# Three bf16 parts in place of one f32 factor in a grouped edge sum, and the work of two queues apart in the dense stage ahead of it

## The chip, the cores and the metric

The kernel runs on one core of a Trainium2 chip. The metric is the device time of one launch in microseconds (us). Before the change it was 4467.27 us, the median of three runs (4464.16 to 4471.73). The profile is of one further execution of 4458.33 us. The engines are named as in the profile: PE (TensorE matmul; PEld are its weight loads), DVE (VectorE), ACT (ScalarE), POOL (GpSimd), SP (the engine that only issues DMAs).

## The reference

Two graph layers with residual and layer norm stand behind each other, over N = 12500 nodes with 128 features and 200000 edges (`src`, `dst`, sorted by `dst`):

```
x = layernorm(x + L0(x, edge_index))
x = layernorm(x + L1(x, edge_index, edge_weight))

L0, dense part:  z = relu(layernorm(combined @ W1 + b1));  return z @ W2 + b2
L1:  row, col = edge_index[0], edge_index[1]
     deg = segment_sum(edge_weight, row);  deg = where(deg < 0.5, deg + 1, deg)
     h = relu(x @ W.T + b)
     out = segment_sum((edge_weight / deg[row])[:, None] * h[col], row)
```

L0's `combined` are four weighted sums over the edges (views) after batch norm and relu. L1 multiplies a node's row of `h` by an edge's weight and adds it up at the other end of the edge.

## The kernel before

The program is a row of stages with a barrier of all engines between them. Layer 0 (node table, sorting of the edges, the four weighted sums, statistics) takes the first 2690 us and isn't touched. Two stages matter here.

**The dense stage** (2690 to 3105 us, lines 1876 to 2214) goes over 25 quads of 512 nodes. For quad q, SP loads the four transposed views (`a_again`, 1 MB, L1920) and the rows of x (`x_again`, L1924), ACT turns the views into `view` (L2078), PE multiplies them by W1 into `pz` (L2010), DVE norms z, PE multiplies by W2 into `py` (L2034), DVE adds x, norms, and stores x1, and a last matmul gives `h1`, the rows of `h` for layer 1. The biases of x (`b2`) are added to the loaded x by POOL (`add_bias`, L1976). Engine bodies are software pipelines: in its body q PE, DVE and ACT do z of quad q, y of quad q-1 and h1 of quad q-2; ACT makes the view of quad q+1 there. SP's body q is a fixed list: load views and x of quad q, store x1 and h1 of quad q-3, and store gathered rows (`store_early`). All loads and stores wait in that order on one instruction stream.

POOL also gathers, in this stage, the first rows that layer 1 needs: the first 5 quads of `h1` are stored a second time (`h1_low`), and from quad 7 on POOL gathers 4 tiles of 128 rows for each of 3 buckets per quad (`gather_early`, L1985, 12 indirect DMAs a quad, 196 in all) into 6 rooms. In body q SP waits for the three buckets gathered in POOL's turn q-1 and writes them to `early_rows` (L1951). A room is gathered into again when its store has landed.

**Layer 1** (3105 to 4457 us, lines 2216 to 2703) goes over 49 buckets of 256 nodes, each in 4 steps r. A step n = (q, r) holds on PE: `pick_rows` (L2508: 8 f32 matmuls; 4 windows with 2 blocks of 128 rows each, a 0/1 matrix `pick` picks the rows of the static slots out of `held`), `sum_dense` (L2529: 12 matmuls), `spread_nodes` of step n+1 (L2497: 4 bf16 matmuls), `sum_windows` (L2541: 8 matmuls). DVE, in the same step: `spread_weights` of step n+1 (L2618), `match` of step n+1 (L2630, makes `pick` from what `spread_nodes` left in PSUM), and `unpack` of the next bucket's step r; after r = 0 of each bucket it also does `sum_up` of the bucket before (L2644 to L2666) and `unpack_windows` (L2582 to L2591). ACT copies the picked rows out of PSUM (`take_rows`, L2467) and makes the windows' weights (`weigh_windows`). POOL gathers 20 tiles a bucket (L2415), one bucket ahead. Before the first bucket SP loads `held` in 16 pieces (L2374), which PE awaits at once. An f32 matmul shows as two MATMUL records, a bf16 matmul as one.

Of the kernel before, what the change touches and what calls it, by code (L numbers as in the profile page):

```python
# [4 lines left out]
P = 128  # L5
F = 128
# [96 lines left out]
def resnorm_gnn(nc, x, src, dst, edge_weight, W_ft, b_ft, W_conv, b_conv, velocity_factor,  # L103
# [48 lines left out]
    with top:  # L152
# [1618 lines left out]
        with ExitStack() as both:  # L1771
# [100 lines left out]
            with ExitStack() as ctx:  # L1872
# [41 lines left out]
                def _(sp):  # L1914
                    def load(q):
                        if missing(q):
# [4 lines left out]
                            .then_inc(loaded[q.h], 16)  # L1921
                        after(sp, y_dev, q.c - 1)
# [32 lines left out]
                    def body(q):  # L1955
                        load(q)
                        store(x1_rows, x1, x1_ready, x1_stored, q.back(3))
                        store(h1_table, h1, h1_ready, h1_stored, q.back(3))
                        store_low(q.back(3))
                        store_early(q)  # L1960

                    quads(sp, body)
# [7 lines left out]
                def _(pool):  # L1970
                    def add_bias(q):
                        if missing(q):
                            return
                        pool.wait_ge(x_loaded[q.h], landed(q))
                        for t, k, n in stretches(q):
                            last = nc.gpsimd.tensor_tensor(  # L1976
                                x_in[q.h][0:n, t:t + k, :], x_in[q.h][0:n, t:t + k, :],
                                b2_all[0:n, :].unsqueeze(1).to_broadcast([n, k, F]), ALU.add)
                        last.then_inc(x_biased, 1)

# [10 lines left out]
                    for c in range(NQ):  # L1991
                        add_bias(Quad(c, c % 2))
                        if c == EARLY_AT:
                            for h in range(2):
                                pool.wait_ge(low_stored[h], 16 * ((LOW_QUADS + 1 - h) // 2))
                        if c >= EARLY_AT:
                            for b in range(EACH_QUAD * (c - EARLY_AT),
                                           min(EACH_QUAD * (c - EARLY_AT + 1), NB)):
                                gather_early(b)
# [131 lines left out]
                def _(dve):  # L2131
# [43 lines left out]
                    def norm_y(q):  # L2175
                        if missing(q):
                            return
                        chain = Chain(dve, y_step, STEPS * q.c)
                        dve.wait_ge(y_summed, q.c + 1)
# [12 lines left out]
                    def add_h1(q):  # L2192
# [5 lines left out]
                        if isinstance(q.c, int) and 2 <= q.c < LOW_QUADS + 2:  # L2198
                            dve.wait_ge(low_stored[q.h], 16 * (q.c // 2))
# [14 lines left out]
        with nc.If(is_grouped()):  # L2214

            with ExitStack() as ctx:
# [25 lines left out]
                pick = [tensor(ctx, f"g_pick{e}", [P, PW, BLOCKS, P]) for e in range(2)]  # L2242
# [31 lines left out]
                held_in = sem(ctx, "g_held_in")  # L2274
# [66 lines left out]
                def _(sp):  # L2341
# [30 lines left out]
                    def load_held(w):  # L2372
                        at = sp.value_load(win_at[0:1, w:w + 1], min_val=0, max_val=N - BLOCKS * P)
                        sp.dma_start(held[:, w, :, :], h1_table[bass.ds(at, BLOCKS * P), :]  # L2374
                                     .rearrange("(t p) f -> p t f", p=P)).then_inc(held_in, 16)
# [48 lines left out]
                def _(act):  # L2424
# [62 lines left out]
                def _(pe):  # L2487
# [13 lines left out]
                    def pick_rows(q, r, j):  # L2501

                        n, e = step(q, r), even(q, r)
                        if j == 0:
                            pe.wait_ge(pick_ready, n + 1)
                            after(pe, copied, n - 1)
                        for i in range(BLOCKS):
                            last = nc.tensor.matmul(pw[e][:, j, :], pick[e][:, j, i, :],  # L2508
                                                    held[:, r * PW + j, i, :],
                                                    start=(i == 0), stop=(i == BLOCKS - 1))  # L2510
# [48 lines left out]
                    pe.wait_ge(held_in, 16 * BLOCKED)  # L2559
# [3 lines left out]
                def _(dve):  # L2563
# [134 lines left out]
                    for r in range(PARTS):  # L2698
                        unpack(Quad(0, 0), r)
                    for i in range(3):  # L2700
# [328 lines left out]
```

## Time and profile before

| what | us |
|---|---|
| median of 3 runs | 4467.27 |
| profiled execution | 4458.33 |
| its span, first to last instruction | 4456.7 |
| PE busy (share of the span) | 3481.9 (78%) |
| DVE, ACT, POOL busy | 3335.2 (75%), 2588.8 (58%), 2938.4 (66%) |
| mean granted clock of TensorE (1 is full) | 0.895 |

The page's strip of the span in 40 slices of 111 us shows where each engine is full:

```profile
PE   6467677777777777089898826776899999999998
DVE  2888888888888888888888875555566767767766
ACT  3455555555555555167777713333677777777776
POOL 3577777777777777176676610675677777777775
```

The dense stage is in slices 25 to 28, layer 1 in slices 29 to 40. A busy share is in tenths; 9 is 90% or more.

### The profile page before, as it was taken

What the parts mean: (1) busy time and instruction counts of PE and PEld (TensorE: products, weight loads), DVE (VectorE), ACT (ScalarE), POOL (GpSimd) and SP (SyncE); (2) the same over time, 40 slices, a digit from 0 to 9 for tenths busy, and PEclk for the clock granted to TensorE, in tenths of its full rate; (3) what the DMA queues carried; (4) which work ended last, traced back from release to release, by engine and by line L of the source; (5) the groups of instructions that cost most, each with busy time, mean ns of one, the idle gap of its engine ahead of it and who ended that gap; (6) DMA issues with size and microseconds to landing.
All of it is one profiled execution on the core that took longest, in us unless ns stands there. A gap on an engine that the chain in (4) does not pass through costs nothing. (4 is left out here: it accounts for less than half of the span.)

```text
span 4456.7 us, 106142 instructions
## 1 busy us (share of the span) xinstructions
PE 3481.9 (78%) x26695; PEld 3062.6 (69%) x26695; DVE 3335.2 (75%) x9767; ACT 2588.8 (58%) x6421; POOL 2938.4 (66%) x3003
## 2 busy tenths in 40 slices
PE   6467677777777777089898826776899999999998
PEld 4355555555555555088888825665899999999998
DVE  2888888888888888888888875555566767767766
ACT  3455555555555555167777713333677777777776
POOL 3577777777777777176676610675677777777775
PEclk9688888888888888599999968998999999999999
DMA  5334344444344444178888893665333333333332
GB/s 149 98 106 109 106 110 111 106 110 110 107 110 107 110 110 111 27 193 205 202 206 203 205 275 103 194 203 158 81 71 71 72 69 70 69 69 72 72 69 52
DMA packets 593524, 533.10 MB, mean 120 GB/s; under 512 B 330741, under 2 KB 488001, under 8 KB 593447
## 3 DMA queue, kind: packets, MB, share of 16 engines
q1 hardware_dynamic: 454310, 302.03, 24.3%
q0 software_dynamic: 95728, 195.53, 19.1%
q10 hardware_dynamic: 43409, 34.66, 2.4%
q8 instruction: 31, 0.51, 0.0%
q14 instruction: 46, 0.38, 0.0%
HBM read 348.87 MB, written 183.04 MB: 119 GB/s over the span
## 5 line engine op out<-in xcount | busy, mean ns | idle before, releaser
L838 POOL DMA_INDIRECT w_src_row<-node_table,w_at_src x1099 | 1107.3, 1008 | 340.0 <-issue 272.5
L2415 POOL DMA_INDIRECT edge_room<-h_table,g_at_dst x980 | 931.5, 950 | 387.0 <-issue 314.8
L1550 PE MATMUL w_pw<-w_weighed,w_row_in 128*128 128x224 f32 x3140 | 628.4, 357 | 173.3 <-ACT w_weighed L1517 109.3
L1550 PEld LDWEIGHTS w_pw<-w_weighed,w_row_in 128*128 128x128 f32 x3140 | 582.6, 191 | 218.9 <-DMA w_row_in<-gathered 103.9
L1563 POOL DMA_INDIRECT w_row_in<-node_table,w_at_late x471 | 484.3, 1028 | 255.3 <-issue 194.6
L949 PE MATMUL w_pr<-ident_b,w_slots 128*56 128x128 bf16 x1570 | 165.3, 244 | 500.1 <-ACT w_apart L891 460.9
L2630 DVE TENSOR_TENSOR g_pick<-g_sp,g_node_f 128x1024 f32<-128x1024 f32 x196 | 239.5, 1222 | 355.8 <-PE g_sp L2497 277.2
L949 PEld LDWEIGHTS w_pr<-ident_b,w_slots 128*56 128x56 bf16 x1570 | 107.1, 117 | 565.3 <-ACT w_apart L891 480.4
L2529 PE MATMUL g_ps<-edge_room,g_same 128*128 128x129 f32 x3920 | 470.7, 275 | 0.0
L1517 ACT ACTIVATE w_weighed<-w_put,aberr_room 128x56 f32<-128x56 f32 x1570 | 398.3, 329 | 107.6 <-DVE w_put L1483 95.4
L2529 PEld LDWEIGHTS g_ps<-edge_room,g_same 128*128 128x128 f32 x3920 | 454.3, 192 | 0.0
L2508 PE MATMUL g_pw<-g_held,g_pick 128*128 128x128 f32 x3136 | 388.8, 278 | 38.1 <-DMA g_held<-h_table 21.2
L2618 DVE TENSOR_SCALAR g_same<-g_iota_f,g_lo,g_record 128x256 f32<-128x256 f32 x1176 | 410.7, 417 | 7.9 <-DVE g_lo L2608 7.9
L985 PE MATMUL w_rec<-w_vals,w_hot_f 128*49 128x112 f32 x3140 | 412.2, 298 | 1.9 <-issue 1.9
L2508 PEld LDWEIGHTS g_pw<-g_held,g_pick 128*128 128x128 f32 x3136 | 367.3, 193 | 47.3 <-DVE g_pick L2630 25.8
L1490 DVE TENSOR_TENSOR w_weighed<-w_put,aberr_room 128x280 f32<-128x280 f32 x942 | 368.0, 446 | 41.3
L985 PEld LDWEIGHTS w_rec<-w_vals,w_hot_f 128*49 128x49 f32 x3140 | 376.5, 148 | 28.4 <-issue 17.8
L2541 PE MATMUL g_ps<-edge_room,g_win_same 128*128 128x129 f32 x3136 | 392.9, 278 | 0.0
L891 ACT ACTIVATE w_apart<-w_pr,w_neg_p 56x640 bf16<-56x640 f32 (+1 forms) x471 | 338.1, 718 | 50.5 <-PE w_pr L959 17.1
L2541 PEld LDWEIGHTS g_ps<-edge_room,g_win_same 128*128 128x128 f32 x3136 | 365.7, 192 | 0.0
L868 ACT COPY w_at_src<-src_i 128x7 int32 (+1 forms) x157 | 30.8, 196 | 552.8 <-DMA w_src_row<-node_table,w_at_src 519.8
L2441 ACT ACTIVATE g_win_same<-src_hi,g_win_record 128x256 f32<-128x256 bf16 x784 | 334.2, 496 | 9.9
(314 smaller groups left out, 6785.1 us busy)
## 6 DMA issues: line engine op xcount, KB each, us to landing
gathered<-w_src_row SPq DMA_DIRECT2D x157, 462.0 KB
w_row_in<-gathered SPq DMA_DIRECT2D x157, 462.0 KB
aggT<-w_total SPq DMA_DIRECT2D x157, 224.0 KB
aggT<-w_zeros ACTq DMA_DIRECT2D x157, 159.5 KB
a_in<-aggT SPq DMA_DIRECT2D x50, 500.0 KB
a_again<-aggT SPq DMA_DIRECT2D x24, 1024.0 KB
w_src_row<-node_table,w_at_src POOLq DMA_INDIRECT x1099
edge_room<-h_table,g_at_dst POOLq DMA_INDIRECT x980, 2.6
```

Source lines behind the costliest of these rows:

```text
L838: pool.indirect_dma_start(src_row[q.h][:, k, :], None, node_table, bass.IndirectOffsetOnAxis(ap=at_src[q.h][:, k:k + 1], axis=0),).then_in ...
L891: nc.scalar.activation(apart[0:rows_, 0:width], pr[0:rows_, 0:width], ACT.Abs, bias=neg_p[0:rows_, 0:1]).then_inc(seen, 1)
L985: last = nc.tensor.matmul(rec[0:NB, :, :], hot_f[q.h][:, t, :], vals[q.h][:, :, t, :], start=(t == 0), stop=(t == SPT - 1))
L1490: last = nc.vector.tensor_tensor(weighed[b % 4][:, :, v, :], put[b % 4][:, :, :], aberr[:, v, here].unsqueeze(2).to_broadcast([P, TPU, WIN ...
L1517: last = nc.scalar.activation(weighed[b % 4][:, k, v, :], put[b % 4][:, k, :], ACT.Copy, scale=aberr[:, v, bass.ds(u * TPU + k, 1)])
L1550: last = nc.tensor.matmul(pw[b % 4][:, :, :], row_in[s][:, b % 2 * TPU + k, 0:F], weighed[b % 4][:, k, :, :], start=(k == 0), stop=(k == T ...
L1563: pool.indirect_dma_start(row_in[s][:, EARLY + a, :], None, node_table, bass.IndirectOffsetOnAxis(ap=at_late[s][:, a:a + 1], axis=0),).the ...
L2415: pool.indirect_dma_start(h_row[r][:, j, 0:F], None, h1_table, bass.IndirectOffsetOnAxis(ap=at_dst[r][:, j:j + 1], axis=0),).then_inc(rows ...
L2508: last = nc.tensor.matmul(pw[e][:, j, :], pick[e][:, j, i, :], held[:, r * PW + j, i, :], start=(i == 0), stop=(i == BLOCKS - 1))
L2529: last = nc.tensor.matmul(ps[q.h][t][:, :], same[r][:, j, t * P:(t + 1) * P], rows_of(q, r, j), start=(r == 0 and j == 0), stop=False, ski ...
L2541: last = nc.tensor.matmul(ps[q.h][t][:, :], win_same[e][:, j, t * P:(t + 1) * P], win_row[e][:, j, :], start=False, stop=(r == PARTS - 1 a ...
L2618: last = nc.vector.tensor_scalar(same[r][:, j, :], iota_f[:, :], lo[r][:, j:j + 1], record[r][:, j, 1:2], ALU.is_equal, ALU.mult)
```

## The change

In the dense stage SP's load of the views is taken out of `load` and runs one quad ahead (`load_views` of quad q+1 in body q, that of quad 0 ahead of the loop). The bias of x goes from POOL to DVE, to the head of `norm_y`. POOL's program of this stage is then the 196 gathers alone, behind a wait for the stores of `h1_low`. `add_h1` waits for those stores in its loop form too.

In layer 1 `held` is split into three bf16 tensors, before the buckets: ACT rounds it to bf16 (part 0), DVE subtracts that from `held`, ACT rounds the rest (part 1), DVE subtracts, ACT rounds (part 2). This goes over the four steps' slices of `held` one after the other, and each slice has a semaphore of its own for its four loads. `pick` becomes bf16, and each of the 8 f32 matmuls of `pick_rows` becomes three bf16 matmuls added up in PSUM.

```
-                    def load(q):
+                    def load_views(q):
                         after(sp, view_ready, q.c - 1)
                         sp.dma_start(a_in[q.h]...)
+                    def load_x(q):
                         after(sp, y_dev, q.c - 1)
...
                     def body(q):
-                        load(q)
+                        load_views(q.back(-1))
+                        load_x(q)
...
-                    for c in range(NQ):
-                        add_bias(Quad(c, c % 2))
-                        if c == EARLY_AT:
-                            for h in range(2):
-                                pool.wait_ge(low_stored[h], 16 * ((LOW_QUADS + 1 - h) // 2))
-                        if c >= EARLY_AT:
-                            for b in range(EACH_QUAD * (c - EARLY_AT), ...):
-                                gather_early(b)
+                    for h in range(2):
+                        pool.wait_ge(low_stored[h], 16 * ((LOW_QUADS + 1 - h) // 2))
+                    for b in range(NB):
+                        gather_early(b)
...
                     def norm_y(q):
+                        dve.wait_ge(x_loaded[q.h], landed(q))
+                        for t, k, n in stretches(q):
+                            last = nc.vector.tensor_tensor(x_in..., x_in..., b2_all..., ALU.add)
...
-                pick = [tensor(ctx, f"g_pick{e}", [P, PW, BLOCKS, P]) for e in range(2)]
+                held_part = [tensor(ctx, f"g_held_part{i}", [P, BLOCKED, BLOCKS, F], BF16) for i in range(3)]
+                pick = [tensor(ctx, f"g_pick{e}", [P, PW, BLOCKS, P], BF16) for e in range(2)]
...
+                    def part_of(r, i):
+                        at = slice(r * PW, (r + 1) * PW)
+                        if i == 0:
+                            act.wait_ge(held_in[r], 16 * PW)
+                        else:
+                            act.wait_ge(rest_ready, 2 * r + i)
+                        nc.scalar.copy(held_part[i][:, at, :, :], held[:, at, :, :])\
+                            .then_inc(part_ready[i], 1)
                     weigh_windows(Quad(0, 0), 0)
+                    for r in range(PARTS):
+                        for i in range(3):
+                            part_of(r, i)
                     buckets(act, body)
...
+                            if isinstance(q.c, int) and q.c == 0:
+                                pe.wait_ge(part_ready[2], r + 1)
                         for i in range(BLOCKS):
+                            for k in range(3):
-                            last = nc.tensor.matmul(pw[e][:, j, :], pick[e][:, j, i, :], held[:, r * PW + j, i, :], ...)
+                                last = nc.tensor.matmul(pw[e][:, j, :], pick[e][:, j, i, :], held_part[k][:, r * PW + j, i, :], ...)
...
                     match(Quad(0, 0), 0)
+                    for r in range(PARTS):
+                        for i in range(2):
+                            rest_of(r, i)
                     buckets(dve, body)
```

POOL in the dense stage, before (`x_again` is the loaded x, `early_room` a room of gathered rows):

```order
L1969 UNCONDITIONAL_BRANCH
L1976 ISA
L1976 TENSOR_TENSOR x_again<-x_again,b_all 128x512 x8
L1985 DMA early_room<-h_low,pre_at 128x128 x12
L1976 TENSOR_TENSOR x_again<-x_again,b_all 128x512
```

and now, to the end of the stage:

```order
L1575 UNCONDITIONAL_BRANCH
L162 ISA
L1975 UNCONDITIONAL_BRANCH
L1981 DMA early_room<-h_low,pre_at 128x128 x196
L1872 UNCONDITIONAL_BRANCH
```

A bias stood ahead of every 12 gathers; now nothing stands between them.

DVE at the start of layer 1, before (the last two rows are the first of the bucket loop):

```order
L2618 TENSOR_SCALAR g_same<-g_iota_f,g_lo,g_record 128x256 x6
L2630 TENSOR_TENSOR g_pick<-g_sp,g_node_f 128x1024
L2618 TENSOR_SCALAR g_same<-g_iota_f,g_lo,g_record 128x256 x6
L2630 TENSOR_TENSOR g_pick<-g_sp,g_node_f 128x1024
L2602 TENSOR_SCALAR g_code_i<-g_record 128x6
```

and ACT at the same place now (`g_held_part` are the bf16 parts; the copy to `edge_room` is `take_rows` of the first step):

```order
L2434 ACTIVATE src_lo<-g_iota_f,g_neg_lo 128x256 x4
L2438 ACTIVATE src_hi<-src_lo,g_one_c 128x1024
L2443 ACTIVATE g_win_same<-src_hi,g_win_record 128x256 x4
L2487 CAST g_held_part<-g_held 128x1024 x12
L2469 COPY edge_room<-g_pw 128x4x128
```

All 12 roundings stand ahead of ACT's first `take_rows`; in the same way 8 subtractions (L2722) stand on DVE between the first two rows' `g_pick` and the second `g_same`.

## Rows read from the trace of the kernel before

**Rows 1.** Two stretches: start:end and length, busy us of each engine, clock, DMA.

```profile
2806.00:3075.00 269.00, 205.48 (x1110) 178.82 (x1107) 144.34 (x500) 94.67 (x163) 205.54 (x211) 0.91 0.64 203
3200.00:3800.00 600.00, 591.65 (x5382) 586.10 (x5381) 422.77 (x1459) 453.48 (x919) 425.92 (x449) 1.00 0.32 70
```

**Rows 2.** The page's chain that ended last, by line.

```profile
PE g_ps L2529 9%; PE g_pw L2508 6%; PE g_ps L2541 5%; DVE g_same L2618 2%; DVE g_pick L2630 1%; PE g_sp L2497 1%; DVE w L2653 1%; DVE g_win_code L2582 0%; DVE g_ystat L2660 0%; DVE g_ymom L2664 0%; DVE g_low L2644 0%; DVE g_degree L2648 0%; DVE g_win_from L2588 0%; DVE g_degree L2651 0%; DVEq L40 0%
```

**Rows 3.** Timeline of PE, layer 1: start, us, engine line op, count, [idle before].

```profile
3523.57 2.05 PE L2508 MATMUL g_pw<-g_held,g_pick 128*128 128x128 f32 x16 [0.48 <-DVE g_pick L2630]
3530.21 1.95 PE L2508 MATMUL g_pw<-g_held,g_pick 128*128 128x128 f32 x16
...
3550.21 2.05 PE L2508 MATMUL g_pw<-g_held,g_pick 128*128 128x128 f32 x16 [0.25 <-DVE g_pick L2630]
```

**Rows 4.** Timeline of all engines through steps r = 0 and 1 of a bucket.

```profile
3567.85 0.39 PE L2497 MATMUL g_sp<-ident_b,g_in_win 128*128 128x128 bf16 x4
...
3568.07 2.00 PE L2541 MATMUL g_ps<-edge_room,g_win_same 128*128 128x129 f32 x16
3568.27 1.23 DVE L2630 TENSOR_TENSOR g_pick<-g_sp,g_node_f 128x1024 f32<-128x1024 f32 x1 [2.01 <-PE g_sp L2497]
...
3569.91 1.95 PE L2508 MATMUL g_pw<-g_held,g_pick 128*128 128x128 f32 x16
...
3571.70 2.40 PE L2529 MATMUL g_ps<-edge_room,g_same 128*128 128x129 f32 x20
...
3575.82 1.21 DVE L2630 TENSOR_TENSOR g_pick<-g_sp,g_node_f 128x1024 f32<-128x1024 f32 x1
...
3578.28 0.94 POOL L2415 DMA_INDIRECT edge_room<-h_table,g_at_dst  x1 [1.56 <-DVE g_at_dst L2604]
```

**Rows 5.** Groups by line and shape: busy us, mean ns of one, idle before.

```profile
L2508 PE MATMUL g_pw<-g_held,g_pick 128*128 128x128 f32 x3136 | 388.8, 278 | 38.1 <-DMA g_held<-h_table 21.2 <-DVE g_pick L2630 16.8
...
L2436 ACT ACTIVATE src_hi<-src_lo,g_one_c 128x1024 bf16<-128x1024 bf16 x196 | 225.1, 1148 | 6.4
...
L1985 POOL DMA_INDIRECT early_room<-h_low,pre_at x196 | 186.1, 950 | 58.1 <-issue 56.2 <-DMA h_low<-h 1.1
...
L2497 PEld LDWEIGHTS g_sp<-ident_b,g_in_win 128*128 128x128 bf16 x784 | 60.4, 98 | 11.9 <-DVE g_in_win L2591 9.4
```

**Rows 6.** Timeline at the start of layer 1.

```profile
3114.32 17.83 SPq L2374 DMA_DIRECT2D g_held<-h_table  x16
...
3133.86 3.78 PE L2508 MATMUL g_pw<-g_held,g_pick 128*128 128x128 f32 x16 [21.23 <-DMA g_held<-h_table]
...
3141.02 2.00 PE L2541 MATMUL g_ps<-edge_room,g_win_same 128*128 128x129 f32 x16
```

**Rows 7.** One tile, x, 2806 to 3075 us: ns min/median/max, first and last start.

```profile
L2182 DVE TENSOR_TENSOR y<-py,x_again x16: 672/675/685, 2812.0 to 3064.6; 128x512 f32<-128x512 f32 x16
...
L1976 POOL TENSOR_TENSOR x_again<-x_again,b_all x16: 1263/1272/1285, 2821.7 to 3070.0; 128x512 f32<-128x512 f32 x16
```

**Rows 8.** One line, the early gathers, in the same columns.

```profile
L1985 POOL DMA_INDIRECT early_room<-h_low,pre_at x196: 940/944/1189, 2806.7 to 3075.1; - x196
```

**Rows 9.** Timelines of SP, of ACT and of PE in the dense stage.

```profile
2853.58 4.11 SPq L1951 DMA_DIRECT2D early_rows<-early_room  x3
2857.88 0.57 SPq L1920 DMA_DIRECT2D a_again<-aggT  x1
...
2865.73 2.92 ACT L2078 ACTIVATE view<-a_again,bn_bias_c,bn_scale_c 128x512 f32<-128x512 f32 x4 [5.03 <-DMA a_again<-aggT]
...
2799.05 7.17 PE L2010 MATMUL pz<-w,view 128*128 128x256 f32 x32 [1.77 <-ACT view L2078]
2812.85 7.17 PE L2010 MATMUL pz<-w,view 128*128 128x256 f32 x32 [1.73 <-ACT view L2078]
...
3079.55 3.72 PE L2010 MATMUL pz<-w,view 128*128 128x256 f32 x16 [1.82 <-ACT view L2078]
```

**Rows 10.** The page's DMA issues: the last number is us to landing.

```profile
edge_room<-h_table,g_at_dst POOLq DMA_INDIRECT x980, 2.6
```

More of the change, by code:

```diff
@@ L1921, in load @@
                             .then_inc(loaded[q.h], 16)
+                    def load_x(q):
+                        if missing(q):
+                            return
                         after(sp, y_dev, q.c - 1)
@@ L1970, in _ @@
                 def _(pool):
[L1971 to L1979, printed above, removed]
                     def gather_early(b):
@@ L2178, in norm_y @@
                         chain = Chain(dve, y_step, STEPS * q.c)
+                        dve.wait_ge(x_loaded[q.h], landed(q))
+                        for t, k, n in stretches(q):
+                            last = nc.vector.tensor_tensor(
+                                x_in[q.h][0:n, t:t + k, :], x_in[q.h][0:n, t:t + k, :],
+                                b2_all[0:n, :].unsqueeze(1).to_broadcast([n, k, F]), ALU.add)
+                        last.then_inc(x_biased, 1)
                         dve.wait_ge(y_summed, q.c + 1)
@@ L2197, in add_h1 @@
                             dve.wait_ge(h1_stored[q.h], landed(q.back(2)))
-                        if isinstance(q.c, int) and 2 <= q.c < LOW_QUADS + 2:
+                        if not isinstance(q.c, int):
+                            dve.wait_ge(low_stored[q.h], 16 * ((LOW_QUADS + 1 - q.h) // 2))
+                        elif 2 <= q.c < LOW_QUADS + 2:
                             dve.wait_ge(low_stored[q.h], 16 * (q.c // 2))
@@ L2273, in resnorm_gnn @@
                         "result_ready"))
-                held_in = sem(ctx, "g_held_in")
+                held_in = [sem(ctx, f"g_held_in{r}") for r in range(PARTS)]
+                part_ready = [sem(ctx, f"g_held_part_ready{i}") for i in range(3)]
+                rest_ready = sem(ctx, "g_held_rest_ready")
                 early_in = [sem(ctx, f"g_early_in{h}") for h in range(2)]
@@ L2506, in pick_rows @@
                             after(pe, copied, n - 1)
+                            if isinstance(q.c, int) and q.c == 0:
+                                pe.wait_ge(part_ready[2], r + 1)
                         for i in range(BLOCKS):
-                            last = nc.tensor.matmul(pw[e][:, j, :], pick[e][:, j, i, :],
-                                                    held[:, r * PW + j, i, :],
-                                                    start=(i == 0), stop=(i == BLOCKS - 1))
+                            for k in range(3):
+                                last = nc.tensor.matmul(pw[e][:, j, :], pick[e][:, j, i, :],
+                                                        held_part[k][:, r * PW + j, i, :],
+                                                        start=(i == 0 and k == 0),
+                                                        stop=(i == BLOCKS - 1 and k == 2))
                         if j == PW - 1:
@@ L2699, in _, with rest_of @@
                         unpack(Quad(0, 0), r)
+                    def rest_of(r, i):
+                        at = slice(r * PW, (r + 1) * PW)
+                        dve.wait_ge(part_ready[i], r + 1)
+                        nc.vector.tensor_tensor(held[:, at, :, :], held[:, at, :, :],
+                                                held_part[i][:, at, :, :], ALU.subtract)\
+                            .then_inc(rest_ready, 1)
                     for i in range(3):
```

6 lines of the change are left out of this document (2 added, 4 removed).

## The prediction, before the result was known

> **What bounds the kernel now.** I read the strip of 40 slices first, then the chain that ended last, then two stretches by engine, and last the timelines of the two stages that the change touches. In layer 1 PE is the bound: it is busy 591.65 of 600 us at a granted clock of 1.00 (2.4 GHz), while DVE has 423, ACT 453 and POOL 426 [rows 1], and the chain that ended last runs over PE's lines L2529, L2508 and L2541 [rows 2]. In the dense stage no engine is full by its busy time. There POOL has 205.5 of 269 us and PE 205.5 [rows 1], but POOL's gathers have 56.2 us of issue time between them [rows 5], which is time it can't use otherwise. With it POOL is full, and SP's fixed list couples that to PE: SP stores three gathered buckets for 4.11 us and only then issues the next load of views at 2857.88; ACT idles 5.03 us for that load and starts the view at 2865.73 [rows 9].
>
> **Part 1: the picks on PE.** In the bucket shown, PE's pick starts at 3569.91 and the next group at 3571.70 [rows 4]. So 8 f32 matmuls, 16 records, take 1.79 us, 0.112 each. Four bf16 matmuls of the same 128x128 shape, each with its own weight load, take from 3567.85 to 3568.07 [rows 4]: 0.22 us, 0.055 each. The new pick is 24 of these, 1.32 us. It saves 0.47 us a step.
>
> A step is now 1.79 (pick), 24 records of sum_dense at the same 0.112 (2.68), 0.22 (spread) and 3568.07 to 3569.91 (windows, 1.84), together 6.53. But not every step can give 0.47. PE waits for DVE once a bucket, 0.48 and 0.25 us in two neighbours [rows 3], 16.8 us in all [rows 5]. This is the third pick of a bucket, and its cause is DVE's chain after r = 0: match of r = 1 starts at 3568.27, then come unpack, sum_up of the bucket before, unpack_windows, six spread_weights, and match of r = 2 ends at 3575.82 + 1.21 = 3577.03 [rows 4]. That is 9.18 us after the spread that released it (3567.85). PE needs 2.06 to its next pick and 6.53 for the step, 8.59, so it is 0.59 early (0.48 of it recorded as idle); with a step of 6.06 it would be 1.06 early. The chain on DVE isn't shortened by the change: match reads the same f32 from PSUM and writes as many elements. That step therefore gives nothing, and a bucket gives 3 x 0.47 = 1.41, from 26.64 (3523.57 to 3550.21, [rows 3]) to 25.2. Over 49 buckets that is **69 us**.
>
> Who is late next? POOL waits 1.56 us once a bucket for DVE's at_dst [rows 4]; 1.41 of that goes, so POOL is nearly full but a bucket ahead, and doesn't hold PE. ACT's part of a step isn't touched. If the DVE chain were no limit, all 196 steps would gain: 92 us, the upper end. The lower end of the saving is below zero and stands under the rivals, since the trace shows bf16 pairs of this shape only four at a time.
>
> **Part 2: splitting held, once.** SP issues 16 loads in 17.83 us from 3114.32, 1.11 each; PE starts 3133.86 - 3132.15 = 1.7 us after the last issue [rows 6]. The first four are issued by 3118.8 and so landed by 3120.5. A slice is 3 roundings and 2 subtractions of 128x1024 in turn. The nearest rows are ACT's 128x1024 at 1148 ns [rows 5] and DVE's match of 128x1024 at 1.22 us [rows 4]: 3.45 + 2.44 = 5.9, and 6.3 with four hand-overs of 0.1 (between an engine's end and the next one's start; the gap before match, 0.2, is the largest I would expect). PE's first pick can then start near 3127, 7 us earlier than now, but that is worth nothing: all 12 roundings stand on ACT ahead of its first take_rows, and sum_windows of step 0 waits for that. Four slices end at 3120.5 + 25.2 = 3145.7, take_rows adds 0.6 and some hand-over, so sum_windows starts near 3146.5 instead of 3141.02 [rows 6]: 5.5 late. PE idles some 13 us before it and starts again slow, as its first pick of layer 1 does now (3.78 us for what later takes 1.95 to 2.05, [rows 3, 6]); today that price is paid once, and the new slow start falls on sum_windows and the next pick: 1.8 more. DVE's 8 subtractions end with ACT, and POOL's gathers of bucket 1 start as much later, but have a bucket of lead. I take **8 us** lost; the bounds are 4 (ACT and DVE hand over at once) and 15 (hand-overs of 0.4 each, 5 us more).
>
> **Part 3: the dense stage.** POOL's 196 gathers run from 2806.7 to 3075.1 [rows 8], 268.4 us for 195 starts. By their own rows they need 186.1 + 56.2 = 242.3, 1.24 each [rows 5]; the 26 us between are the biases (1272 ns each, [rows 7]) and waits for x. Without these a quad's 12 gathers take 14.9 us. PE's quads from number 8 to 24 take (3079.55 - 2812.85) / 16 = 16.67 each, while the pace just before the gathers is 13.8 (2799.05 to 2812.85) [rows 9]. Three things change together. POOL's turn has no bias. The views of quad q+1 are issued in SP's body q, behind the stores of body q-1, a whole quad sooner. x's load no longer stands between the gathers.
>
> The slowest of what is left is POOL. The last quad's views (24) are issued once SP has stored the 15th group of gathers: 2806.7 + 15 x 14.9 = 3030.2, landed by 3032.8 (2.6 us, [rows 10]). 0.3 later they are issued, 7.9 later they have landed (2857.88 to 2865.73), the view takes 2.9, and pz of quad 24 starts near 3043.9 instead of 3079.55 [rows 9]: **36 us** sooner. PE's own pace of 13.8 would allow 2812.85 + 16 x 13.8 = 3033.7, so 46 is the upper end. The tail behind that pz stays as it is; POOL ends at about 3050, and x1 of quad 21, which DVE's norm of quad 23 needs stored, is stored behind the 16th group, some 2 us before it is needed.
>
> The bias on DVE is a 128x512 add; its nearest row is y, 675 ns [rows 7], and POOL's own 1272 bounds it above. DVE has 269 - 144 us free there [rows 1], and the add stands in the time in which DVE waits for PE's next pz, so I cost it at nothing. If that cover were gone, 25 quads would give 17 us back. The lower end of the part is zero gain, if the loads, now closer together, land later.
>
> **The sum.** 69 + 36 - 8 = 97 us off the profiled execution: 4458.33 to 4361. The median of the runs lies 8.9 above the profiled one; off 4467.27 the same 97 leave **4371**.
>
> **Rivals.** *The dense stage doesn't get shorter* (SP's stores or the loads' landing set the quads). For it: the loads are late in most quads now, and each 1 MB load shares the DMA engines (busy 0.64) with gathers and stores [rows 1]. Against it: the loads get a whole quad more lead. 69 - 8 = 61 off: 4406.
>
> *All four steps gain*, if DVE's chain gives way, say because a bf16 pick is written faster. For it: two matches stand in that chain. Against it: the input stays f32 in PSUM. 92 + 36 - 8 = 120 off: 4347.
>
> *The weight loads stop hiding.* Slower than before: 24 short products need 24 loads of `pick`, three times as many as there are blocks, and nothing long stands beside them. A bf16 load of this shape lasts 98 ns [rows 5]. If a load and its product took 98 ns a pair, a pick would cost 2.35 instead of 1.79, +0.56 in three steps of a bucket (the fourth hides it in DVE's chain): +82, and with -36 and +8 the time is 4521. It decides from 82 ns a pair on, where 147 steps lose what the dense stage gives (28 net). Against it stand the four pairs at 55 ns, also behind f32 groups; for it, that four could draw on loads made ahead and 24 not.
>
> The Trainium skill ("TensorE: Matmul & The Clock Gate", section "Back-to-back issue gap") speaks for this rival: in a sustained stream of load and matmul pairs it gives about 81 ns a pair at 128 columns, and calls some 56 ns the gap of a matmul by itself. By 81 a pick takes 1.94, the steps lose 22 us, and the time would be 4461, within 0.2% of before. The runs of four pairs here side with 56, and no run here has more than four.
>
> **How the numbers follow.** Forecast 0.70, all four steps 0.08, dense stage unchanged 0.13, loads at or near 98 ns 0.04, loads near 82 ns 0.05. The first three are faster. What a measurement of this kernel can tell from no change is about 0.2%, 9 us. So faster 0.91, same 0.05, slower 0.04. The forecast's own spread comes from 4 to 15 for the split, 20 to 46 for the dense stage and a few us in the steps: 4355 to 4395. The range takes in both milder rivals and leaves out the loads: 4342 to 4415.
>
> **What would show it.** PE's picks: 24 records in 1.3 us, plain steps near 6.06, the third pick of a bucket still about 7.1 behind the second with more than 0.9 us of idle put down to g_pick, buckets of 25.2. sum_windows of step 0 starts some 25 us after the first slice of `held` has landed. POOL's early gathers in one run of about 243 us, quads of 15 us, and few waits of ACT for the views. It would be wrong if picks take over 1.9 us, if POOL and not DVE is who PE waits for in layer 1, or if the quads still take over 16 us.

## The result, and the profile after

| | us | runs |
|---|---|---|
| before, median | 4466.73 (4464.16 to 4471.73) | 4 |
| changed kernel, median | 4368.12 (4357.09 to 4370.33) | 4 |
| ratio, with 95% interval | 0.9773 (0.9754 to 0.9792) | |
| forecast | 4371, range 4342 to 4415 | |
| profiled execution of the changed kernel | 4370.33, span 4368.7 | 1 |

The forecast took 97 us off; the medians differ by 98.6. Set beside each other, the two traces give the account by stage (each stretch is measured inside its own trace, so that a shift ahead of it doesn't count):

| stretch | before | after | difference | forecast |
|---|---|---|---|---|
| start to the first pz of the dense stage (layer 0, not touched) | 2695.62 | 2705.90 | +10.3 | 0 |
| pz of quad 0 to pz of quad 24 | 383.9 | 346.3 | -37.6 | -36 |
| pz of quad 24 to the first memset of layer 1 | 28.2 | 30.4 | +2.2 | 0 |
| that memset to the first pick of step 1 | 35.1 | 40.3 | +5.2 | +8 |
| from there to the end (49 buckets) | 1313.9 | 1245.8 | -68.1 | -69 |

The column adds up to the 88.0 us between the spans. The 10.3 us of layer 0 are taken as no part of the change: its code is the same, the profiled execution of before (4458.33) lay below all its other runs, and over all traces of this case the line ranges from 2695.6 to 2732.5. Without it the other four lines come to -98.3, next to the 98.6 between the medians.

First the picks. This is the timeline of all engines in the kernel after, one bucket of layer 1, in the columns of [rows 3, 4]: L2526 is now the pick, L2548 sum_dense, L2512 the spread, L2560 sum_windows, L2648 DVE's match.

```profile
3499.98 0.39 PE L2512 MATMUL g_sp<-ident_b,g_in_win 128*128 128x128 bf16 x4
...
3500.41 1.22 DVE L2648 TENSOR_TENSOR g_pick<-g_sp,g_node_f 128x1024 bf16<-128x1024 f32 x1 [2.16 <-PE g_sp L2512]
...
3502.05 1.50 PE L2526 MATMUL g_pw<-g_held_part,g_pick 128*128 128x128 bf16 x24
...
3503.39 2.45 PE L2548 MATMUL g_ps<-edge_room,g_same 128*128 128x129 f32 x20
...
3506.12 0.39 PE L2512 MATMUL g_sp<-ident_b,g_in_win 128*128 128x128 bf16 x4
...
3507.66 1.21 DVE L2648 TENSOR_TENSOR g_pick<-g_sp,g_node_f 128x1024 bf16<-128x1024 f32 x1
...
3508.93 1.51 PE L2526 MATMUL g_pw<-g_held_part,g_pick 128*128 128x128 bf16 x24 [0.58 <-DVE g_pick L2648]
...
3515.08 1.50 PE L2526 MATMUL g_pw<-g_held_part,g_pick 128*128 128x128 bf16 x24
...
3521.22 1.50 PE L2526 MATMUL g_pw<-g_held_part,g_pick 128*128 128x128 bf16 x24
```

24 bf16 products take 3503.39 - 3502.05 = 1.34 us, 0.056 each, no more than the groups of four took before: their weight loads add nothing. A plain step is 3521.22 - 3515.08 = 6.14, where it was 6.53. The third pick of the bucket still waits for DVE and starts 6.88 behind the second. Four neighbouring buckets are 25.43, 25.25, 25.53 and 25.31 long.

The groups of layer 1, in the columns of [rows 5]:

```profile
L2526 PE MATMUL g_pw<-g_held_part,g_pick 128*128 128x128 bf16 x4704 | 296.7, 220 | 38.4 <-DVE g_pick L2648 28.5 <-ACT g_held_part L2487 9.8
...
L2548 PE MATMUL g_ps<-edge_room,g_same 128*128 128x129 f32 x3920 | 481.5, 278 | 0.0
...
L2648 DVE TENSOR_TENSOR g_pick<-g_sp,g_node_f 128x1024 bf16<-128x1024 f32 x196 | 239.5, 1222 | 261.3 <-PE g_sp L2512 243.1 <-issue 18.2
...
L2487 ACT CAST g_held_part<-g_held 128x1024 bf16<-128x1024 f32 x12 | 12.2, 1042 | 10.5 <-DVE g_held L2722 10.5
```

PE's wait for DVE's pick grew from 16.8 us [rows 5] to 28.5: a part of what the shorter pick gives is waited away once a bucket. For the rows that POOL gathers PE doesn't wait at all (the 0.0 of L2548). The match takes the same 1222 ns with a bf16 output.

The stretches by engine, in the columns of [rows 1]: the dense stage while the gathers run (a little shorter than the stretch of before), and the same 600 us of layer 1.

```profile
2815.00:3060.00 245.00, 201.23 (x1157) 176.29 (x1155) 161.80 (x552) 100.22 (x173) 185.52 (x194) 0.97 0.71 220
3200.00:3800.00 600.00, 585.28 (x6432) 578.66 (x6432) 448.69 (x1538) 480.05 (x973) 451.73 (x474) 1.00 0.35 74
```

In layer 1 POOL went from 426 to 452 us, for 474 gathers at 0.95. With the 0.30 that lies between two gathers in a row, that is 474 x 1.25 = 593 of 600: POOL is full to within some 7 us.

The dense stage, by PE's pz, SP's loads and ACT's views (columns of [rows 9]), and by the early gathers (columns of [rows 8]):

```profile
2821.23 7.17 PE L2001 MATMUL pz<-w,view 128*128 128x256 f32 x32 [1.72 <-ACT view L2069]
2835.17 7.17 PE L2001 MATMUL pz<-w,view 128*128 128x256 f32 x32 [1.87 <-ACT view L2069]
...
2918.55 8.86 PE L2001 MATMUL pz<-w,view 128*128 128x256 f32 x32 [1.83 <-ACT view L2069]
2934.13 7.17 PE L2001 MATMUL pz<-w,view 128*128 128x256 f32 x32 [1.82 <-ACT view L2069]
2948.41 8.86 PE L2001 MATMUL pz<-w,view 128*128 128x256 f32 x32 [2.21 <-ACT view L2069]
...
3052.23 3.72 PE L2001 MATMUL pz<-w,view 128*128 128x256 f32 x16 [0.65 <-ACT view L2069]
```

SP's loads of the views 10 and 24, and ACT's view of quad 22:

```profile
2832.32 0.58 SPq L1920 DMA_DIRECT2D a_again<-aggT  x1
...
3044.28 0.56 SPq L1920 DMA_DIRECT2D a_again<-aggT  x1
```

```profile
3021.11 2.93 ACT L2069 ACTIVATE view<-a_again,bn_bias_c,bn_scale_c 128x512 f32<-128x512 f32 x4 [1.34 <-DMA a_again<-aggT]
```

The early gathers:

```profile
L1981 POOL DMA_INDIRECT early_room<-h_low,pre_at x196: 941/947/1222, 2815.5 to 3061.4; - x196
```

The gathers run in one piece, 245.9 us for 195 starts, 1.26 each. The first seven quads beside them go at PE's own 13.9, the last nine at (3052.23 - 2918.55) / 9 = 14.85. SP issues the loads of the views every (3044.28 - 2832.32) / 14 = 15.1 us, the pace of 12 gathers. Until quad 16 PE lives off the quad of lead that the views have; in quads 17, 19, 20 and 22 ACT waits 0.36 to 1.34 us for the load. Four of the last nine have a pz of 8.86 instead of 7.17 us. The granted clock of two neighbouring quads (columns as above):

```profile
2918.00:2934.00 16.00, 13.18 (x68) 11.35 (x68) 9.89 (x33) 6.37 (x12) 12.04 (x14) 0.89 0.72 223
2934.00:2949.00 15.00, 12.15 (x71) 10.74 (x72) 10.31 (x34) 6.41 (x11) 11.43 (x12) 1.00 0.72 219
```

A part of the first ran at 1.2 GHz, the second all at 2.4. PE's idle time ahead of the two was the same, 1.83 and 1.82, so what it did just before doesn't tell them apart. Of the 16 pz from quad 8 to quad 23 ten were slow before the change and four after it, and the granted clock of the stretch rose from 0.91 [rows 1] to 0.97; the forecast has no term for that, and no run shows its share of the gain.

The start of layer 1, in the columns of [rows 6]; the slices of held are L2487 on ACT and L2722 on DVE:

```profile
3089.26 17.84 SPq L2376 DMA_DIRECT2D g_held<-h_table  x16
...
3096.00 1.03 ACT L2487 CAST g_held_part<-g_held 128x1024 bf16<-128x1024 f32 x1
...
3101.88 2.72 PE L2526 MATMUL g_pw<-g_held_part,g_pick 128*128 128x128 bf16 x24 [9.85 <-ACT g_held_part L2487]
...
3118.64 0.58 ACT L2469 COPY edge_room<-g_pw 128x512 f32<-128x512 f32 x1
...
3119.36 3.78 PE L2560 MATMUL g_ps<-edge_room,g_win_same 128*128 128x129 f32 x16 [10.78 <-ACT edge_room L2469]
```

PE's first pick comes 12.6 us after SP began the loads, where it came 19.5 after [rows 6]; then PE stands for 10.78 us, because take_rows (3118.64) stands on ACT behind all twelve roundings. sum_windows (L2560) starts 30.1 us after the loads began instead of 26.7, and starts slow: 3.78 us for what takes 2.00 later.

### The profile page after: what moved, and what is told of

Its sections match the earlier page's. It is cut to its first block and busy times, and to the rows that moved or that the text cites. A ratio compares the mean times of both kernels' runs of the same rounds, so it can differ in the third digit from the quotient of the medians.

```text
span 4368.7 us, 109313 instructions
## 1 busy us (share of the span) xinstructions
PE 3386.5 (78%) x28263; PEld 2966.8 (68%) x28263; DVE 3365.1 (77%) x9801; ACT 2602.2 (60%) x6433; POOL 2912.2 (67%) x2977
## 5 line engine op out<-in xcount | busy, mean ns | idle before, releaser
L2548 PE MATMUL g_ps<-edge_room,g_same 128*128 128x129 f32 x3920 | 481.5, 278 | 0.0
L2548 PEld LDWEIGHTS g_ps<-edge_room,g_same 128*128 128x128 f32 x3920 | 454.3, 192 | 0.0
L2648 DVE TENSOR_TENSOR g_pick<-g_sp,g_node_f 128x1024 bf16<-128x1024 f32 x196 | 239.5, 1222 | 261.3 <-PE g_sp L2512 243.1
L2560 PE MATMUL g_ps<-edge_room,g_win_same 128*128 128x129 f32 x3136 | 394.6, 279 | 10.8 <-ACT edge_room L2469 10.8
L1981 POOL DMA_INDIRECT early_room<-h_low,pre_at x196 | 187.4, 956 | 284.9 <-DMA h_low<-h 225.5
L2560 PEld LDWEIGHTS g_ps<-edge_room,g_win_same 128*128 128x128 f32 x3136 | 367.3, 192 | 10.9 <-issue 10.9
L2434 ACT ACTIVATE src_lo<-g_iota_f,g_neg_lo 128x256 bf16<-128x256 f32 x784 | 334.0, 500 | 12.5 <-DVE g_in_win L2609 12.5
```

The costliest lines, as they stand in the source:

```text
L2548: last = nc.tensor.matmul(ps[q.h][t][:, :], same[r][:, j, t * P:(t + 1) * P], rows_of(q, r, j), start=(r == 0 and j == 0), stop=False, ski ...
L2560: last = nc.tensor.matmul(ps[q.h][t][:, :], win_same[e][:, j, t * P:(t + 1) * P], win_row[e][:, j, :], start=False, stop=(r == PARTS - 1 a ...
```

## The experiments

Ratios are to the kernel before on the same chip, whose median was 4485.85 (7 runs), 4486.33 (13) and 4479.72 (11) in the three sessions. Differences in us are between medians of one session, or, against the changed kernel, between ratios (0.001 is 4.5 us). Where an expectation names a time, it counts from the 4467 of the first measurement; the bases here are 13 to 19 us higher, so differences are compared. The diffs are shortened; those of the dense stage leave out the wait of add_h1 that goes with the views.

**The dense stage alone.** Layer 1 as before, the dense stage as changed:

```diff
 # layer 1: before
-def load(q):          # SP: views and x of quad q
+def load_views(q): ...
+def load_x(q): ...
-def add_bias(q): ...  # POOL
+# norm_y, DVE: x_again + b_all
```

> Layer 1 as before, only the dense stage changed. Account of the prediction, with the sizes the trace of after shows: pz of quad 0 to pz of quad 24 takes about 346 us instead of 384, layer 1 is unchanged (bucket 26.8 us), so the time is 36 to 40 us under before: 4427 to 4431. Rival (the two parts help each other, the dense part alone gives less than 20): over 4447.

Measured: 4448.59, ratio 0.9919 (0.9900 to 0.9938), 37 us less, as expected. pz of quad 0 to pz of quad 24: 345.7 us, as in the changed kernel.

**Layer 1 alone.** The other half:

```diff
 # dense stage: before
+held_part = three bf16 parts; part_of (ACT), rest_of (DVE)
-matmul(pw, lhsT=pick f32, rhs=held f32)
+for k in range(3): matmul(pw, pick bf16, held_part[k])
```

> The dense stage as before, only layer 1 changed. Account: 68 us gained in the buckets, 5 lost at the start, so 60 to 65 under before: 4402 to 4407, buckets of 25.4 us. Rival (the buckets gain less without the dense part): over 4420.

Measured: 4429.52, ratio 0.9866 (0.9850 to 0.9883), 56 us less, 4 short of the 60 expected; the quads take 384.4, as before. In its trace layer 1, from the first memset to the end, is 65.9 us shorter than before, and the time ahead of the dense stage is the longest of all traces. The two halves together are 0.0215 below 1, the whole 0.0227 and, measured again (below), 0.0232: they add, with 5 to 8 us left over that lie within the intervals.

**One product instead of three.** Only the first part of held is multiplied, so the rows picked lack the two smaller parts:

```diff
-for k in range(3):
+for k in range(1):
     last = nc.tensor.matmul(pw[e] ...
```

> Of the changed kernel, one bf16 product per block instead of three: parts 1 and 2 of the picked rows are made but left out of the sum. PE's step falls by 16 records of 0.056, 0.9 us, from 6.14 to 5.24. If POOL is full now (20 gathers at 1.25 us, 25.1 us a bucket), a bucket stays at 25.1 and the time falls by 10 to 25 us, the second number if PE can first use up the lead that POOL has. If only DVE's chain in the third step limited the buckets, a bucket would be 3 x 5.24 + 7 = 22.7 and the time would fall by 125 us.

Measured: 4372.77, ratio 0.9744 (0.9728 to 0.9760). Two thirds of the pick's products gone, 0.9 us a step or 176 us of PE's work, give some 11 to 13 us, at the lower end of what the first reading expects (the intervals overlap a little). The group of sum_dense shows where it goes:

```profile
L2548 PE MATMUL g_ps<-edge_room,g_same 128*128 128x129 f32 x3920 | 542.9, 284 | 90.9 <-DMA edge_room<-h_table,g_at_dst 75.1 <-DVE g_same L2636 10.9
```

PE now waits 75.1 us for gathered rows, where the changed kernel waited none. While POOL's lead lasts, the first four whole buckets, the other reading (22.7) holds: 22.4 to 22.9 a bucket, with DVE's chain as the limit. These are the third picks of two of them:

```profile
3171.94 0.62 PE L2526 MATMUL g_pw<-g_held_part,g_pick 128*128 128x128 bf16 x8 [1.31 <-DVE g_pick L2648]
...
3194.34 0.62 PE L2526 MATMUL g_pw<-g_held_part,g_pick 128*128 128x128 bf16 x8 [1.24 <-DVE g_pick L2648]
```

From then on buckets are 25.2 on the mean, POOL's 20 gathers at 1.25 to 1.26. With PE quick enough, POOL is the bound.

**A shorter chain on DVE.** unpack_windows of the next bucket goes from step 0, where it stands between the matches of r = 1 and r = 2, to step 2:

```diff
 if r == 0:
     sum_up(q.back(1))
-    unpack_windows(q.back(-1))
 if r == 1:
     norm(q.back(1))
+if r == 2:
+    unpack_windows(q.back(-1))
```

> The changed kernel with unpack_windows (six small DVE instructions, 1.1 us) moved from after sum_up to step r = 2 of the bucket, so that the DVE chain ahead of the third pick is 1.1 us shorter. If DVE's chain alone holds the third pick, its wait of 0.7 to 1 us ends, a bucket falls from 25.4 to 24.6 and the time by 35 to 40 us. If POOL is full too, a bucket stays at 25.1 to 25.2 and the time falls by 8 to 20 us; PE's wait then moves to the rows that POOL gathers.

Measured: 4366.01, ratio 0.9727 (0.9711 to 0.9744), 18 to 21 us less than the changed kernel, the upper end of the reading in which POOL is full too. The groups of pick and sum_dense:

```profile
L2526 PE MATMUL g_pw<-g_held_part,g_pick 128*128 128x128 bf16 x4704 | 296.1, 220 | 9.8 <-ACT g_held_part L2487 9.8
...
L2548 PE MATMUL g_ps<-edge_room,g_same 128*128 128x129 f32 x3920 | 490.6, 279 | 7.3 <-DMA edge_room<-h_table,g_at_dst 6.3 <-DVE g_same L2636 0.2
```

The wait for DVE's pick is gone as a whole. The first buckets run at 4 x 6.14 = 24.55; once POOL's lead is used up, after some 20 buckets, they are 24.6 to 25.6 long, 25.1 on the mean, and PE waits for gathered rows: 6.3 us of it is recorded as idle time, and the group of sum_dense is 9 us longer than in the changed kernel (490.6 against 481.5).

**The same edit in the kernel before**, with f32 picks and the old dense stage (the diff is the one above).

> The kernel before, with f32 picks and the old dense stage, but with unpack_windows of the next bucket done in step 2 instead of step 0, so that it no longer stands between the matches of r = 1 and r = 2. Theory (DVE's chain, and not PE, set the third pick before the change too): the wait of PE for g_pick goes, every step is PE's own 6.53, a bucket 26.1 instead of 26.7, and 17 us (the wait that is recorded) to 31 us (0.63 x 49) go. Rival (PE's step was the limit already and the recorded wait is only the order in which two things end): less than 8 us.

Measured: 4445.99, ratio 0.9932 (0.9919 to 0.9945), 30 to 34 us less, the upper end of the theory's 17 to 31 or a little over it. Two of its picks, a whole bucket apart, on PE's timeline, and the group:

```profile
3501.94 1.95 PE L2508 MATMUL g_pw<-g_held,g_pick 128*128 128x128 f32 x16
...
3528.06 1.95 PE L2508 MATMUL g_pw<-g_held,g_pick 128*128 128x128 f32 x16
```

```profile
L2508 PE MATMUL g_pw<-g_held,g_pick 128*128 128x128 f32 x3136 | 384.0, 276 | 21.5 <-DMA g_held<-h_table 21.5
```

26.12 is 4 x 6.53 exactly, and no wait for g_pick is left. So DVE's chain, not PE, set the third pick before the change too, and moving six short instructions is worth nearly half of the 68 us that the three bf16 products gave.

**The shorter chain, and 16 gathers instead of 20.** The fifth tile of each step is loaded by SP from fixed rows of the table, so that tile's gather is left out:

```diff
-for j in range(LIVE):
+for j in range(LIVE - 1):
     pool.indirect_dma_start(
...
+sp.dma_start(h_row[r][:, LIVE - 1, 0:F], h1_table[0:P, :])
```

> The kernel with the shorter DVE chain, and of every five gathers of a step POOL issues four; the fifth tile is loaded by SP as 128 fixed rows, so these rows are the wrong ones (left out of the computation: the gather of one tile in five). POOL then needs 20 us a bucket. If POOL was what kept the bucket at 25.1 to 25.2, PE's four steps of 6.14 now set it: 24.6 us, 25 to 30 us under the kernel with the shorter chain. If DVE or ACT sets it, the time doesn't fall.

Measured: 4347.92, ratio 0.9692 (0.9676 to 0.9708), 16 us below the shorter chain; the direction as expected, the size smaller. Two picks a bucket apart, and the group of sum_dense (here L2558):

```profile
3703.58 1.50 PE L2536 MATMUL g_pw<-g_held_part,g_pick 128*128 128x128 bf16 x24
...
3728.13 1.50 PE L2536 MATMUL g_pw<-g_held_part,g_pick 128*128 128x128 bf16 x24
```

```profile
L2558 PE MATMUL g_ps<-edge_room,g_same 128*128 128x129 f32 x3920 | 481.4, 278 | 0.0
```

24.55 in every bucket, and PE waits for nothing: this is PE's floor. The size was smaller because the shorter chain by itself was nearer to that floor than expected: its first buckets ran off POOL's lead, and on the whole only 0.3 to 0.4 a bucket was left, x 49 = 15 to 20.

**Views a quad ahead, bias left on POOL.** Of the dense stage's change, only the order of SP's loads:

```diff
-load(q)
+load_views(q.back(-1))
+load_x(q)
```

> Layer 1 as before. In the dense stage only SP's load of the views is a quad ahead; the bias stays on POOL between the gathers. If POOL's turn sets the quads (12 gathers and a bias, 16.2 us, and the wait for x), they stay at 16.2 to 16.5 and only the lag of one load at the end is saved: 10 to 25 us under before, ratio 0.994 to 0.998. If SP's order alone was the cause, this gives the whole gain of the dense part: 36 us, ratio 0.992.

Measured: 4460.30, ratio 0.9940 (0.9924 to 0.9957), 26 us less, about the upper end of the first reading and short of the second. The pz of quads 13 and 23 in its trace:

```profile
2904.93 8.86 PE L2016 MATMUL pz<-w,view 128*128 128x256 f32 x32 [2.10 <-ACT view L2084]
...
3066.73 8.57 PE L2016 MATMUL pz<-w,view 128*128 128x256 f32 x32 [4.09 <-ACT view L2084]
```

Up to quad 12 the quads run at 13.9, off the views' lead; these ten take (3066.73 - 2904.93) / 10 = 16.2 each, POOL's turn of 12 gathers and a bias. The order of the loads takes away one limit, and POOL's turn is the next.

**Bias on DVE, the loads in the order of before.** The other half of the dense change: POOL only gathers, DVE adds the bias ahead of y.

```diff
-for c in range(NQ): add_bias(...); gather_early(...)   # POOL
+for b in range(NB): gather_early(b)
+# norm_y, DVE:
+dve.wait_ge(x_loaded[q.h], landed(q))
+nc.vector.tensor_tensor(x_in, x_in, b2_all, ALU.add)
```

> Layer 1 as before. In the dense stage the bias is on DVE and the gathers run free, but SP loads views and x of quad q in body q as before. POOL's turn is 14.9 to 15.0 us, but each load of views still waits behind the store of the gathers of the body before. Account: quads of 15 us and one load's lag more at the end than with the views ahead: 20 to 28 us under before, ratio 0.994 to 0.9955. If the order of the loads alone mattered: no gain, 0.999 to 1.001.

Measured: 4495.52, ratio 1.0025 (1.0015 to 1.0034), 9 us slower, where 20 to 28 faster was expected: a miss. The four kernels, with the time from pz of quad 0 to pz of quad 24 and ACT's wait for views (8 to 9 us of each wait is for quad 0):

| | loads as before | views a quad ahead |
|---|---|---|
| bias on POOL | 383.9, waits 36.6 | 360.9, waits 20.5 |
| bias on DVE | 394.9, waits 38.7 | 346.3, waits 11.3 |

The bias on DVE, with the gathers free, costs 11 us by itself; on top of the views ahead it gives 14.6. The trace of this kernel, just ahead of the gathers, shows a reason (timelines of DVE, SP, ACT):

```profile
2790.95 0.68 DVE L2171 TENSOR_TENSOR x_again<-x_again,b_all 128x512 f32<-128x512 f32 x1
...
2791.74 0.69 DVE L2178 TENSOR_TENSOR y<-py,x_again 128x512 f32<-128x512 f32 x1
...
2794.09 0.38 SPq L1928 DMA_DIRECT2D x_again<-in_x  x1
...
2796.33 0.68 SPq L1920 DMA_DIRECT2D a_again<-aggT  x1
...
2803.97 2.93 ACT L2068 ACTIVATE view<-a_again,bn_bias_c,bn_scale_c 128x512 f32<-128x512 f32 x4 [1.12 <-DMA a_again<-aggT]
```

The bias puts 0.79 us (2790.95 to 2791.74) ahead of y. SP's load of x waits for y's moments, and the next load of views stands behind it and three stores in SP's list; so the views come late, ACT waits 1.12, and quads 3 to 6, all ahead of the first gather, take 15.3 on average instead of 14.6. With the gathers running (quads 8 to 23) they take 17.0, where the kernel before took 16.67: as long as the views' load stands behind SP's stores, gathers without a bias between them don't make the quads shorter. The edit frees POOL and burdens DVE at once, and no run has the one without the other.

**The last slices of held later.** Slices 2 and 3 of held are split after the take_rows of steps 0 and 1 instead of ahead of them:

```diff
 take_rows(q, r); weigh_windows(...)
+if q.c == 0 and 1 <= r < PARTS - 1: part_of(r + 1, i)
...
-for r in range(PARTS):
+for r in range(2):
     for i in range(3): part_of(r, i)
```

> The changed kernel with the splitting of the third and fourth slice of held put behind the first and second step instead of ahead of the first: ACT's take_rows of step 0 waits for 6 roundings instead of 12, DVE's subtractions are moved with them. Sum_windows of step 0 starts some 10 us sooner; the later slices delay the picks of steps 2 and 3 by up to 5 each, so that 4 to 8 us are left. If the start of layer 1 costs nothing (POOL, full behind it, sets the end anyway), the time stays within 3 us of the changed kernel.

Measured: 4378.73, ratio 0.9759 (0.9743 to 0.9775), 4 to 6 us below the changed kernel, with intervals that overlap, so a gain isn't shown. The start itself went as expected: in the traces sum_windows of step 0 starts 10.2 to 10.6 us sooner than in two executions of the changed kernel, counted from layer 1's first memset. But the pick of step 3 is only 3.2 to 3.6 sooner, since the later slices hold the picks of steps 2 and 3, and the first pick of the third bucket 0.2 to 0.6. From the first gather to the start of the last, layer 1 is 1243.3 us long, against 1246.6 and 1243.5 in the two.

**The changed kernel once more**, as the mark for the runs above and below.

> The changed kernel as it is, on the same chip as the two below and with more runs, as the mark that they are measured against. Expected: the ratio of its first measurement, 0.977, within 0.002. It also tells whether the 13 us and 20 us that two experiments lay below it belong to the kernels or to the chip they ran on.

Measured: 4371.78, ratio 0.9768 (0.9755 to 0.9781), as expected, in another session: the differences belong to the kernels.

**Both edits on the changed kernel.** The shorter chain and the later slices together:

> The changed kernel with both edits that were tried on it alone: unpack_windows in step 2, and the parts of the last two slices of held worked out after the first steps' take_rows instead of ahead of them. They touch different stages (the steady buckets and the first one), so their savings should add: about 20 + 6 = 26 us less than the changed kernel, a ratio near 0.971 to the kernel before. If the time saved at the start is only handed to POOL, which is full at 25.1 us a bucket, it stays at the 20 of the shorter chain, near 0.9725.

Measured: 4352.39, ratio 0.9727 (0.9711 to 0.9743): 19 us less than the changed kernel in the same session, 2.7% less than before, and faster than both kernels. That is the reading in which the start adds nothing to the shorter chain, as far as the times show. From the first gather to the start of the last it is 1232.7 us, 3.3 less than the shorter chain alone (1236.0), and 979 gathers at 1.25 need 1224: little is left there for either edit.

## Why the prediction was right, by its own steps

**The picks: the sum right, two of its pieces off against each other.** The 24 products took 1.34 (forecast 1.32), so the rivals of weight loads that don't hide are out: the products run at 0.056 in every bucket read, far from 82 ns. The Trainium skill ("TensorE: Matmul & The Clock Gate", section "Back-to-back issue gap") has 81 ns for a sustained stream of such pairs; 24 in a row here don't show it. But a plain step is 6.14, not 6.06: the step counted sum_dense at 2.68, and behind the bf16 pick it takes 3506.12 - 3503.39 = 2.73; with 0.02 on the pick that is the 0.07. The trace of before had this price in it: 16 f32 records take 1.84 behind the bf16 spread (sum_windows), where the 16 of the pick take 1.79 [rows 4]. So the three plain steps of a bucket give 0.39 each, 1.17, and not 1.41. The missing 0.2 came, by luck, from the step that was to give nothing. The third pick is 6.88 behind the second with 0.58 of idle, where 7.1 and more than 0.9 were forecast, because DVE's chain got shorter: between the starts of the two matches it took 7.32 and 7.55 in turn before, 7.43 on the mean of 44 buckets, and takes 7.28 after ([rows 4] has one of the long ones; the row here, 3500.41 to 3507.66, is 7.25). It differs in short instructions and in the spread_weights among them; why these ran closer isn't settled. Buckets too alternate before, 26.65 and 26.88: the forecast went by the shorter one, 26.64. On the mean they fall from 26.75 to 25.34, 1.4 a bucket, 68 us.

**DVE's chain as the limit of the third pick: shown.** It was argued from one row before; taking unpack_windows out of it made the wait vanish with f32 picks (26.12 a bucket) and with bf16 ones (24.55 while POOL keeps up). The rival of four gaining steps was thus right about PE and wrong about DVE, whose chain gave way by 0.15 and not by the 0.47 that it needed.

**POOL "nearly full but a bucket ahead": right, by a hair.** It doesn't hold PE in the changed kernel, but one step further it does: with the shorter chain buckets are 25.1 on the mean against PE's 24.55, with one product 25.2 against the 22.4 to 22.9 of the first ones.

**The start: +5.2 instead of +8.** The mechanism is the one forecast (take_rows behind twelve roundings, a second slow start). The size was off by the slice: 6.3 was forecast with roundings of 1148 ns and hand-overs of 0.1; they take 1042 and well under 0.1, a slice 5.66 ((3118.64 - 3096.00) / 4). sum_windows came 3.4 late instead of 5.5, and the slow start took the remaining 1.8.

**The dense stage: -37.6 for -36, but one reason was incomplete.** The end was worked out from POOL's gathers as the last thing to hold the views, and that came out: 245.9 us in one run for the 243 forecast, and the last load of views 228.8 us behind the first gather (2815.5 to 3044.28) for the 226.4 forecast. That pz of quad 24 came 8.0 behind that load and not 10.8 is luck beside it: the last quad is a short one (its view took 1.91), and the forecast took it for a full one. From pz of quad 8 on it is 231.0 us instead of 266.7, 35.7 less. On the way it looked otherwise than the forecast quads of 15: PE used its lead at 13.9, and only the last nine took 14.85, a little under the 15.1 of 12 gathers. The loads of the views keep POOL's pace all along, and once PE's lead is gone ACT waits for them. The four slow pz fall into the same nine quads and use the same slack: PE's wait for a view is longer only behind a fast quad (2.21 at 2948.41) and the usual 1.82 behind a slow one. What they would cost by themselves isn't shown. What failed is the costing of the bias on DVE "at nothing" as if for any order of the loads: it is free only since the views are issued a quad ahead of the load of x that waits for y in SP's list. With the old list the bias on DVE loses 11 us, with POOL's freedom counted in. "Three things change together" was right; that a full POOL was what held the quads wasn't shown: with the old list the freed POOL brought no gain, and with the views ahead alone the quads fell to POOL's turn of 16.2. So SP's list came first, and POOL second.

**The rival of an unchanged dense stage** (4406) is out by the dense stage alone: 37 us.

The sum has a slip of one: 4467.27 less 97 is 4370 and not 4371. Nothing hangs on it.

## What to carry to other kernels

Follow the wait past the engine that shows it: here a quad waited for views, the views for a place in SP's list, and that place for a result which DVE gave. Moving work off POOL and onto DVE without a change of the list made the kernel slower. And where an engine is 99% busy, look for the one step in a period in which it waits: six short instructions between two matches were worth some 20 us in the changed kernel and 30 in the one before, and could have been had without the larger change. Before shortening a full engine's work further, divide the next one's: 20 gathers at 1.25 stood only 0.3 us a bucket under the period of 25.3.

## What the hardware showed that was not expected

A gather that POOL begins while DVE's f32 subtract of 128x1024 runs in SBUF takes up to 1.98 us instead of 0.95. The timelines of DVE and POOL in the changed kernel, start of layer 1:

```profile
3102.72 1.23 DVE L2722 TENSOR_TENSOR g_held<-g_held,g_held_part 128x1024 f32<-128x1024 f32 x1 [2.06 <-ACT g_held_part L2487]
```

```profile
3103.15 1.61 POOL L2417 DMA_INDIRECT edge_room<-h_table,g_at_dst  x1 [0.30 <-issue]
3105.07 0.94 POOL L2417 DMA_INDIRECT edge_room<-h_table,g_at_dst  x1 [0.30 <-issue]
```

The gather at 3103.15 ends 0.81 us after the subtract's end (3103.95), as if most of a gather could go on only then. Eight traces of this case have these subtracts, and all agree. Each of the 31 gathers that began 0.06 to 0.80 us behind the start of a subtract ended 0.81 to 0.82 after its end; the longest, in the kernel with the later slices, began 0.06 behind it:

```profile
3126.28 1.98 POOL L2417 DMA_INDIRECT edge_room<-h_table,g_at_dst  x1 [0.30 <-issue]
```

A gather that began within 0.03 of the subtract's start, like the one at 3105.07, was not longer, and there the subtract took 1.26 to 1.28 instead of 1.23; nor was one that began in the subtract's last 0.1 us. Why the two get into each other's way wasn't tried; here it costs under 3 us, once.

The other surprise is the 0.05 us that an f32 group loses behind a bf16 one. Where PE doesn't wait, sum_dense takes 2.73 in the steps of every kernel with bf16 picks and 2.68 with f32 picks, some 10 us over the 196 steps.
